# Second attention: softmax values and row sums in one product, normalised after a transpose

## The diff under test

The ones are a 17th column beside the 16 values of a head, so one product with a 32-column operand gives values and sum (the operand's further columns belong to the next head and are not used). The result of the two halves e goes to different halves of the bank: 128x512. ScalarE copies it, TensorE transposes it in four pieces into the same bank, VectorE takes the reciprocal of the 16 sums per query and multiplies, TensorE transposes back in two pieces, and VectorE multiplies by the gate and adds to x. The addition on GpSimd is gone. The value bank is that of the item in both uses, and the maxima 2 and 3 stand next to each other.

```diff
@@ -190,8 +190,7 @@
         v_raw_at = here()
         v_raw = sb("v_raw", [128, 2, 2 * 128])
 
-        v2 = tail[:, 0:768].rearrange("p (s l m w) -> p s l m w", s=2, l=2, m=4)
-        ones2 = tail[:, 768:816]
+        v2 = tail[:, 0:576].rearrange("p (s n) -> p s n", s=2)[:, :, 0:272].rearrange("p s (l m w) -> p s l m w", l=2, m=4)
         v2_ready = sem("v2_ready")
         mx2 = sb("mx2", [128, 2, 8])
         mxr2 = sb("mxr2", [128, 2, 8])
@@ -421,7 +420,7 @@
         tile_flags7 = ["xT_psum", "xT", "qT_psum", "q_psum", "k_psum", "pvc", "pvT", "mxT_psum", "oT", "oT_psum", "on"]
         stage_flags(2, LN + [("parts", 4, 0), ("q_stored0", 16, 0), ("q_stored1", 16, 0), ("v_loaded0", 16, 0), ("v_loaded1", 16, 0), ("v", 1, 0),
                              ("sq", 4, 0), ("mx", 4, 0), ("mparts", 4, 0), ("mxT_psum", 1, 0), ("mxT", 2, 0), ("st", 8, 0), ("p", 8, 0),
-                             ("pv", 1, 0), ("rden", 1, 0), ("on", 1, 0)])
+                             ("pv", 1, 0), ("pvc", 1, 0), ("pvT", 1, 0), ("rden", 1, 0), ("on", 1, 0), ("oT_psum", 1, 0)])
         sel2_in = sem("sel2_in")
         k_in2, q_in2 = ([sem(f"{n}_in2_{u}") for u in range(3)] for n in "kq")
         ff_flags(3)
@@ -2096,10 +2095,9 @@
             P = nc.gpsimd
             pool.wait_ge(loaded_later, LOADS_1)
             bias_split()
-            P.memset(tail[:, 0:816], 0.0).then_inc(v2_ready, 1)
+            P.memset(tail[:, 0:576], 0.0).then_inc(v2_ready, 1)
             pool.wait_ge(v2_ready, 1)
-            P.memset(ones2[:, 0:16], 1.0)
-            P.memset(ones2[:, 32:48], 1.0).then_inc(v2_ready, 1)
+            P.memset(v2[:, :, :, :, 16:34:17], 1.0).then_inc(v2_ready, 1)
             for b in range(NB):
                 if b == 4:
                     bias_rows()
@@ -2403,20 +2401,16 @@
                 pool.wait_ge(F(n).sem, F(n).at(b, k))
                 plain(pool)
 
-            def add(p):
-                wait("on", p, 1)
-                P.tensor_tensor(x[:, p], x[:, p], q_tmp[:], ALU.add).then_inc(x_done.sem, 1)
-
             def lay(b, s):
                 wait(f"v_loaded{s}", b // 2, 16)
                 if b >= 2:
                     wait("pv", b - 2, 1)
                 raw = v_raw[:, s].rearrange("p (l m e d) -> p l m e d", l=2, e=2, d=16)
                 P.tensor_copy(v2[:, s, :, :, 0:16], raw[:, :, :, 0])
-                P.tensor_copy(v2[:, s, :, :, 32:48], raw[:, :, :, 1]).then_inc(F("v").sem, 1)
+                P.tensor_copy(v2[:, s, :, :, 17:33], raw[:, :, :, 1]).then_inc(F("v").sem, 1)
 
             def body(i, s):
-                pp, b, n = i - 2, i, i + 3
+                b, n = i, i + 3
                 def fetch_rows():
                     if 2 <= n + 1 < NB:
                         sum_rows(pool, n + 1)
@@ -2434,8 +2428,6 @@
                         normalise(P, pool, n, 1 - s)
                     else:
                         fetch_rows()
-                if inside(pp):
-                    add(pp)
                 if inside(n) and n >= 2:
                     operands(P, pool, n, 1 - s)
 
@@ -2448,17 +2440,21 @@
             def wait(n, b, k):
                 dve.wait_ge(F(n).sem, F(n).at(b, k))
 
-            def reciprocals(p, s):
-                wait("pv", p, 1)
-                if p > 0:
-                    wait("on", p - 1, 1)
-                V.reciprocal(bc_sb[:, 0:C], bank(2 + s)[:, C:2 * C]).then_inc(F("rden").sem, 1)
-
-            def scale(p, s):
+            def normalise_values(p):
+
+                wait("pvT", p, 1)
+                pv = bank(2 + p % 2).rearrange("p (n w) -> p n w", w=32)
+                V.reciprocal(rden[:, 0:16].unsqueeze(2), pv[:, :, 16:17]).then_inc(F("rden").sem, 1)
                 wait("rden", p, 1)
-                if p > 0:
-                    dve.wait_ge(x_done.sem, NB + p)
-                V.scalar_tensor_tensor(q_tmp[:], bank(2 + s)[:, 0:C], gg[:], bc_sb[:, 0:C], ALU.mult, ALU.mult).then_inc(F("on").sem, 1)
+                for qt in range(2):
+                    t = V.tensor_tensor(q_tmp[:, 128 * qt:128 * (qt + 1)].rearrange("p (m e d) -> p e m d", m=4, e=2),
+                                        pv[:, 8 * qt:8 * qt + 8, 0:16].rearrange("p (e m) d -> p e m d", e=2),
+                                        rden[:, 8 * qt:8 * qt + 8].rearrange("p (e m) -> p e m", e=2).unsqueeze(3).to_broadcast([128, 2, 4, 16]), ALU.mult)
+                t.then_inc(F("on").sem, 1)
+
+            def update(p):
+                wait("oT_psum", p, 1)
+                V.scalar_tensor_tensor(x[:, p], bank(2 + p % 2)[:, 0:C], gg[:], x[:, p], ALU.mult, ALU.add).then_inc(x_done.sem, 1)
 
             def maxima(b, k):
                 wait("sq", b, k + 1)
@@ -2480,13 +2476,13 @@
                         normalise(V, dve, n, 1 - s)
                         operands(V, dve, n, 1 - s)
                 if inside(pp):
-                    reciprocals(pp, s)
+                    normalise_values(pp)
                 if inside(b):
                     maxima(b, 2)
+                    maxima(b, 3)
                 if inside(pp):
-                    scale(pp, s)
+                    update(pp)
                 if inside(b):
-                    maxima(b, 3)
                     wait("mx", b, 4)
                     split3(V, dve, mx2[:], lambda n: mxp2[:, :, n], mxr2[:], F("mparts"), b)
 
@@ -2516,6 +2512,11 @@
                     src = bank(2 + s).bitcast(BF16)[0:24, 0:256].unsqueeze(1).to_broadcast([24, 4, C])
                     for e in range(2):
                         nc.scalar.copy(qop[96:120, b % 3].rearrange("p (m e) n -> p m e n", e=2)[:, :, e], src).then_inc(F("mxT").sem, 1)
+                if inside(p):
+                    act.wait_ge(F("pv").sem, F("pv").at(p, 1))
+                    if p > 0:
+                        act.wait_ge(F("pvT").sem, F("pvT").at(p - 1, 1))
+                    nc.scalar.copy(bc_sb[:].rearrange("p (t e q) -> p e t q", t=2, e=2), bank(2 + p % 2).rearrange("p (e t q) -> p e t q", e=2, t=2)).then_inc(F("pvc").sem, 1)
 
             s2_turns(body)
             for k in LATER[3]:
@@ -2560,15 +2561,24 @@
                 if k == 0:
                     wait("v", p, 1)
                     wait("mxT", p, 2)
-                    if p >= 2:
-                        wait("on", p - 2, 1)
                 wait("p", p, 2 * k + 2)
-                for what in range(2):
-                    for m in range(4):
-                        g = (v2[:, s, lt, m] if what == 0 else ones2)[:, 16 * e:16 * e + 32]
-                        t = MM(bank(2 + s)[32 * m:32 * (m + 1), C * what:C * (what + 1)], g, PT[:, 1024 * k + 256 * m:1024 * k + 256 * (m + 1)],
-                               start=(k == 0 and what == 0), stop=(k == 3), skip_group_check=True)
+                for m in range(4):
+                    at = 288 * s + 34 * (4 * lt + m) + 17 * e
+                    t = MM(bank(2 + p % 2)[32 * m:32 * (m + 1), C * e:C * (e + 1)], tail[:, at:at + 32], PT[:, 1024 * k + 256 * m:1024 * k + 256 * (m + 1)],
+                           start=(k == 0), stop=(k == 3), skip_group_check=True)
                 return t
+
+            def transpose_values(p):
+                wait("pvc", p, 1)
+                for r in range(4):
+                    t = nc.tensor.transpose(bank(2 + p % 2)[:, 128 * r:128 * (r + 1)], bc_sb[:, 128 * r:128 * (r + 1)], ident[:])
+                t.then_inc(F("pvT").sem, 1)
+
+            def transpose_back(p):
+                wait("on", p, 1)
+                for qt in range(2):
+                    t = nc.tensor.transpose(bank(2 + p % 2)[:, 128 * qt:128 * (qt + 1)], q_tmp[:, 128 * qt:128 * (qt + 1)], ident[:])
+                t.then_inc(F("oT_psum").sem, 1)
 
             pe.wait_ge(v2_ready, 2)
             pe.wait_ge(sel2_in, 48)
@@ -2576,7 +2586,7 @@
                 context_pe(pe, k)
 
             def body(i, s):
-                p, b, n = i - 1, i, i + 1
+                pp, p, b, n = i - 2, i - 1, i, i + 1
                 if n == 0:
                     pe.wait_ge(kv_copied.sem, kv_copied.at(LATER[3][0], 0))
                 if inside(p):
@@ -2586,17 +2596,24 @@
                 if inside(p):
                     key_scores(p, 1)
                     values(p, 1 - s, 0)
+                if inside(pp):
+                    transpose_values(pp)
                 if inside(b):
                     scores(b, 3)
                 if inside(p):
                     key_scores(p, 2)
                     values(p, 1 - s, 1)
                     key_scores(p, 3)
+                if inside(pp):
+                    transpose_back(pp)
+                if inside(p):
                     values(p, 1 - s, 2)
                 if inside(n):
                     scores(n, 0)
                 if inside(b):
                     wait("mparts", b, 4)
+                    if inside(pp):
+                        pe.wait_ge(x_done.sem, NB + pp + 1)
                     plain(pe)
                     for qt in range(2):
```

## What the kernel has to compute

```python
def _L1_xattn_ref(q, k, v, gamma):          # q, k, v: B x 128 x 256; 8 heads, 16 rows each
    qh = q.reshape(B, h, dq, Lq); kh = k.reshape(B, h, dq, Lk); vh = v.reshape(B, h, dv, Lk)
    qk = jnp.einsum('bhdq,bhdl->bhql', qh, kh) * scale
    sm = jax.nn.softmax(qk, axis=-1)
    ret = jnp.einsum('bhql,bhdl->bhdq', sm, vh)
    return gamma * ret.reshape(B, Dv, Lq)
x = x + jnp.tanh(g_xattn[1]) * _L1_xattn_ref(_layernorm(x), ctx, ctx, gamma)
```

## Baseline

| what | value |
|---|---|
| median of 3 runs | 1230.79 us (1230.51 to 1230.91) |
| profiled execution | 1231.79 us, its span 1230.0 us |
| stage 2, turns | about 448 to 605 us of the span |
| busy in 520 to 560 us | PE 34.27, VectorE 35.79, ScalarE 27.98, GpSimd 27.50 us |
| granted TensorE clock | 0.85 in 445 to 480 us, 1.00 from 480 to 605 us |
| L2465, maxima, 128x1024 | 64 times, 1206 ns |
| L2506, exponentials, 128x512 | 128 times, 595 ns |
| L2455, reciprocal, 128x256 | 1756 ns |
| L2461, scaling, 128x256 | 469 ns |
| L2085, another stage's 128x128 product out of PSUM on VectorE | 288 ns |
| L2259, another stage's scalar_tensor_tensor into x, 128x256 | 476 ns |
| L2569, value products (two records a call) | 1024 records, 70.3 us busy |

### Its profile

The page is one execution under the profiler, slowest core; times in us unless marked ns, Lnnn a source line. Parts: engine busy times, 40 slices in busy tenths (PEclk is TensorE's granted clock), DMA queues, the critical chain, the costliest instruction groups (busy, mean ns, idle before and its releaser), DMA issues.

```text
span 1230.0 us, 30784 instructions
## 1 busy us (share of the span) xinstructions
PE 1046.8 (85%) x11053; PEld 818.3 (67%) x11053; DVE 815.2 (66%) x2192; ACT 596.2 (48%) x1354; POOL 594.2 (48%) x1153
## 2 busy tenths in 40 slices
PE   4899898998688768888699978999978789979898
PEld 2576676776587624444477756776756589968898
DVE  2566665765455458888488875777765766845575
ACT  2455455555555357766421105666643444346432
POOL 2454655654788388873121117666633426600361
PEclk8899999999889959999989997999979999989999
DMA  5322332333567855543200010111002801234331
GB/s 190 100 89 91 118 100 87 108 127 124 192 202 208 171 158 145 150 127 105 95 1 0 1 41 22 34 34 34 15 25 78 236 6 53 77 117 152 111 113 61
DMA packets 110190, 119.85 MB, mean 97 GB/s; under 512 B 13372, under 2 KB 94484, under 8 KB 109788
## 3 DMA queue, kind: packets, MB, share of 16 engines
q1 hardware_dynamic: 96892, 89.65, 24.0%
q0 software_dynamic: 8256, 22.08, 6.1%
q10 hardware_dynamic: 4896, 6.20, 1.5%
HBM read 68.85 MB, written 49.03 MB: 96 GB/s over the span
## 4 chain that ended last, share of the span: by engine, by line
PE 53%; DVE 18%; issue 9%; DMA 7%; POOL 5%; ACT 5%; SPq 2%; ACTq 0%; DVEq 0%; POOLq 0%
DMA PT<-xs 4%; PE psum L1125 4%; PE psum L2929 2%; DVE mx L2465 2%; DVE mx L888 2%; DVE x L2259 2%; PE psum L2934 2%; PE psum L2942 2%; PE psum L2569 2%; ACT arena L2870 2%; PE psum L1057 2%; PE psum L1108 2%; PE psum L1758 2%; PE psum L1088 2%; PE psum L1059 2%
## 5 line engine op out<-in xcount | busy, mean ns | idle before, releaser
L788 POOL TENSOR_SCALAR veps<-mv 128x1 f32<-128x1 f32 x112 | 33.3, 298 | 209.8 <-DVE mv L775 156.9
L888 DVE TENSOR_REDUCE mx<-psum 128x6 f32<-128x960 f32 (+3 forms) x80 | 80.7, 1009 | 64.9 <-PE psum L1093 63.8
L766 POOL DMA_INDIRECT got<-ys,rows_y x64 | 64.0, 999 | 113.8 <-DMA ys<-yt 91.3
L975 ACT ACTIVATE PT<-psum 128x1024 f32<-128x1024 f32 x64 | 65.5, 1024 | 66.5 <-PE psum L1113 66.5
L2465 DVE TENSOR_REDUCE mx<-psum 128x4 f32<-128x1024 f32 x64 | 77.0, 1206 | 22.3 <-PE psum L2542 22.3
L2506 ACT ACTIVATE PT<-psum 128x512 f32<-128x512 f32 x128 | 69.5, 595 | 20.2 <-PE psum L2553 18.7
L1758 PE MATMUL psum<-xnTh,w7h 128*128 128x256 f32 x256 | 74.4, 291 | 1.0 <-issue 0.7
L2863 ACT ACTIVATE PT<-psum,mx 128x128 f32<-128x128 f32 x256 | 69.8, 396 | 5.5 <-DVE mx L2766 5.5
L1760 PE MATMUL psum<-xnTh,w7l 128*128 128x256 f32 x256 | 72.4, 283 | 0.0
L1759 PE MATMUL psum<-xnTl,w7h 128*128 128x256 f32 x256 | 72.4, 283 | 0.0
L2569 PE MATMUL psum<-PT,arena 128*32 128x256 f32 x1024 | 70.3, 390 | 0.0
(11 more groups left out here) (441 smaller groups left out, 3484.5 us busy)
## 6 DMA issues: line engine op xcount, KB each, us to landing
xs<-qpad SPq DMA_DIRECT2D x34, 512.0 KB, 3.3
PT<-xs SPq DMA_DIRECT2D x78, 128.0 KB, 2.2
ys<-yt SPq DMA_DIRECT2D x78, 128.0 KB, 2.1
ext<-qscr SPq DMA_DIRECT2D x96, 64.0 KB
arena<-in_w SPq DMA_DIRECT2D x16, 320.0 KB, 3.0
w_raw<-in_w SPq DMA_DIRECT2D x12, 384.0 KB, 3.6
ctxT<-in_ctxT SPq DMA_DIRECT2D x34, 128.0 KB, 2.5
q_parts<-kscr SPq DMA_DIRECT2D x66, 64.0 KB, 2.5
```

Of the source, the lines that this page charges most:

```text
L766: pool.indirect_dma_start(out=dst[:, t % 4, k], out_offset=None, in_=ys[:], in_offset=bass.IndirectOffsetOnAxis(ap=rows_y[:, t, k:k + 1], ...
L888: V.tensor_reduce(mx0[:, u0:u0 + m].rearrange("p j e -> p e j"), src, axis=AX.X, op=ALU.max, negate=True).then_inc(F("mx").sem, 1)
L975: A.activation(PT[:, 1024 * r:1024 * (r + 1)], bank(6, 2), ACT.Exp).then_inc(F("p").sem, 1)
```

## A guess before measuring

VectorE was taken to set the 9.72 us turn, then to wait for the transposed values: 14 turns longer by about 1.1 us and 1 us more in each of the last three, 18 us, less one, gave 1248 us, range 1236 to 1258.

## Measured

New time over old: 1.0086, so slower.

The changed kernel took 1240.06 us (median of 14 runs, 1232.55 to 1246.40) beside 1229.55 us for the kernel before (14 runs, 1222.57 to 1234.53). The ratio is 1.0086, 95% interval 1.0062 to 1.0110: slower by about 10.6 us. The two profiled executions took 1239.46 and 1231.79 us, with spans of 1237.6 and 1230.0 us.

What follows compares the result with a forecast made beforehand.

Steps and rivals of the forecast that it cites:

- The reason that carried the forecast: Stage 2, ScalarE: the copy before the first exponential, without idle time, moves exponentials and first value product by about 0.6.
- The growth of a turn: Stage 2: late transposed values delay VectorE's third maximum, so a turn grows by about 1.1 us; 14 turns have both parts.
- 18 us: Stage 2, all turns: 15 us for the growth of 14 turns plus 3 us more for the last three.
- a further 1 each: Last three turns, without rows to combine on VectorE: about 1 us more lost each, bound by the same chain.
- The end of the stage: Start and end of the stage's turns: one us taken off the 18 us.
- The other side: Stage 2: transposed values are there when VectorE asks, 14 turns give back 18 us, time 1213 us; chance of faster 8%.
- The 1.3 us a turn: Stage 2, faster case: a turn gets the saved 1 us and about 0.3 of the shorter last product.

Runs made afterwards that it cites:

- the second trace: The changed kernel run once more without any edit, for another trace; 1239.01 us in its one run.

## Afterwards

### Why the prediction was right about the direction, and where its sum was off

**The main cause.** The change takes work away, and a turn gets longer because VectorE waits for the values in the middle of its own order. This costs 4.4 us over the fifteen turns of the trace; another 4.95 us are lost behind the last turn's split, where nothing overlaps the new steps. (The split is VectorE's last work of a turn, four small operations that split the maxima into three parts; times are counted from its end.) A turn used to be as long as VectorE's chain. In the changed kernel VectorE idles 1.82 us in each turn (2.95 in the last three) in front of the 128x16 reciprocal, behind ScalarE's value copy, the exponential, the key scores, a value product and four transposes, and two maxima that need none of this stand behind the reciprocal. That it is the wait and not the added work is shown by runs that moved work and removed none. With the four transposes moved into TensorE's idle time ahead of the second quarter of key scores, a turn took 8.96 us instead of 10.15, and the kernel ran at 0.9979 (0.9957 to 1.0002) of the time before instead of 1.0086. With one maximum put ahead of the reciprocal the turn was 9.38 us and the ratio 1.0045. With the value copy behind two exponentials instead of ahead of them the turn was 9.37 us and the ratio 1.0018. In each of the three, 0.2 to 0.3 us of a steady turn is another effect, that VectorE's splitting met GpSimd's work less. In the last three turns, where GpSimd does nothing beside the split, the same edits took 0.98, 0.50 and 0.49 us off a turn of 9.74 us: that is the price of the order alone.

**The reason that carried the forecast** was that the copy sits between ScalarE's maxima copies and its first exponential with no slack, so that the values arrive after VectorE asks for them. This held. The copy took 0.59 us (0.6 forecast) and moved the first exponential from 2.38 to 2.85 us behind the split, the halved value product ended 4.96 us behind the split (5.05 forecast), and the reciprocal started at 5.60 (5.95 forecast for the end of the transposes).

**The growth of a turn was mis-sized**: 1.1 us forecast, 0.44 measured in the steady turns. Three terms were too large. The four transposes were taken at 219 ns each, from another stage where they come in pairs and not four in a row; in a row they took 0.60 us and not 0.88, and with the product's end that is 0.35 us. The reciprocal and the two multiplications took 0.78 us and not 0.95, 0.17 us. And from the third maximum to the end of the split the turn now takes 3.78 us where it took 3.92, which the forecast held equal, 0.14 us. Together these are the 0.66 us between 1.1 and 0.44.

**Not every turn grew.** The turns in which VectorE still adds rows of the layer before to x but GpSimd's addition pushed its own splitting onto VectorE's went from 9.94 to 9.74 us: the four small operations of VectorE's split fell there from 1.33 to 0.68 us, and this hides the same growth by the wait. The last three turns, without such rows, grew by 1.16 us each (25.75 to 29.23 us for the three), where 1.1 and a further 1 each had been forecast; that they would lose more than the others, because the new chain and no longer VectorE sets them, was right. All fifteen turns together cost 4.4 us (4.9 in the second trace), and the forecast had put 18 us on them.

**The end of the stage was wrong in sign.** One microsecond had been taken off for start and end. The first two turns did give back 1.6 us (0.8 in the second trace; it is in the 4.4 above), but from the last split to the first weight cast of the next stage the time grew by 4.95 us, from 23.24 to 28.19, more than all the turns. A part is serial: the last item now passes a copy, four transposes, the multiplications and two transposes back, and the context projections of the next stage stand behind them in TensorE's order. They began 13.41 us behind the last split where they had begun at 8.96. With two of the projections put around the transposes the stretch was 25.69 us, at the same low clock. The other part is the clock: the granted TensorE clock was 1.00 there before for as long as TensorE had work, and in both traces of the changed kernel it was 0.50 for 6.8 us. With one maximum put ahead of the reciprocal the last two turns have the same instructions and the clock was 1.00; there the projections began at 11.26 us and the stretch took 25.70 us. So the serial part costs 2.3 us and the lower clock 2.2 up to the projections, and the rest of the 4.95 us lies in the waits for their stores. The Trainium skill, "TensorE: Matmul & The Clock Gate", section "What's actually happening", says that the array's clock is gated according to how busy the engine has been, with 1.2 and 2.4 GHz as its two levels; this case's traces agree on the two levels, with 1.00 and 0.50 granted and nothing between. That low activity alone lowers the clock they do not show: it fell 2.4 and 3.0 us behind the last split in the changed kernel's two traces, in a stretch in which TensorE was busy for 1.31 of 3.5 us, and it stayed at 1.00 through the same stretch in the kernel with one maximum put first.

That the time came into the range of 1236 to 1258 us was in part luck, because two misses partly made up for each other: the turns cost 13.6 us less than forecast (4.4 against 18), and the end about 6 us more (4.95 against a gain of 1). With the turns as measured and the forecast's end, the time would have been about 1233 us, below the range. The measured ratio says 10.6 us, the traces of the stage 9.4 and 9.8 us; the rest lies within the spread of whole runs.

**The other side was possible, but not with the order as changed.** The strongest way to a faster kernel was that the transposed values are there when VectorE asks. With the transposes moved early they were, the reciprocal began 3.72 us behind the split without a wait, and a turn was 0.76 us below the kernel before. The 1.3 us a turn that had been named for that case was too much, since the addition then waits 0.81 us for the transposes back (and about 0.2 us of the 0.76 is that the split met GpSimd less), and the stretch behind the last split stays 2.9 us longer; the gain in time was 0.2%, with an interval (0.9957 to 1.0002) that just includes no gain.

### What to carry to other kernels

Less work on the engine that bounds a loop gains nothing if the shorter piece needs an operand that arrives later than the longer one did. Before moving a step, count from the loop's anchor when each new operand is ready and when the bounding engine asks for it, and put the work that waits for nothing ahead of the work that waits. A new copy in front of the first link of a chain costs most of its length (0.48 of 0.59 us here), and the same four transposes cost 0.98 us a turn more behind a product than in the idle time ahead of it. Count the drain separately: there nothing overlaps the new steps, and TensorE, which idles there, came back at half its clock in six of the seven traces of kernels with the change.

### What the runs showed that was not expected

VectorE's small operations of the split of the maxima, 16 elements wide, took 0.17 to 0.18 us alone and up to 0.67 us while GpSimd worked on data in SBUF. In the trace of the kernel before, in one of the 9.94 us turns:

```profile
563.71 0.73 POOL L2408 TENSOR_TENSOR x<-x,q_tmp 128x256 f32<-128x256 f32 x1 [0.79 <-DVE q_tmp L2461]
...
564.86 0.67 POOL L806 TENSOR_TENSOR xres<-xn,xparts 128x256 f32<-128x256 f32 x1
564.90 0.67 DVE L806 TENSOR_TENSOR mxr<-mx,mxp 128x16 f32<-128x16 f32 x1
```

VectorE's subtraction began 0.04 us behind GpSimd's and ended 0.04 us behind it. In the steady turns of both kernels the third operation of the split met GpSimd in the same way and took 0.53 us, so this is no part of the 0.44 us by which those turns grew. Where GpSimd had finished, the changed kernel's took 0.17, which is most of the 0.4 us between its turns of 10.15 and 9.74 us. This fits the Trainium skill, "SBUF — State Buffer", section "Who interferes with whom": a VectorE instruction with two SBUF inputs, or one in a two-port mode, and a GpSimd instruction that reads SBUF contend for a shared port pair, and the one that issues second blocks until the first is done. No run here moved this collision by itself, so what it costs is read from the traces only.

The clock's fall behind the last split came in both traces of the changed kernel (6.8 us at 0.50), with the value copy put later (6.8), with the transposes put early (3.4), and with projections moved around the transposes (6.8) or into the gap (3.4). It did not come in the kernel with a maximum put first, although that idles in the same way there (1.31 us busy in the first 3 to 3.5 us, the longest idle time 1.49 us in all three traces). What decides it is open.

The first weight cast of the next stage waits for the store of the last projection. That store landed 7.7 us after its issue in the kernel before and 8.2 in the changed kernel; the quickest of the three stores took 2.0 us in each. No run moved it, so what it would be worth to do without that wait is not shown.
